# A mixture-of-experts kernel whose down projection goes from two fp32 instructions to three fp32r passes

### What does this kernel compute?

```python
x = x + 0.5 * ffn(layernorm(x))
x = x + attention(layernorm(x))     # 16 heads of 8, RMS norm of q and k, rope
x = x + 0.5 * ffn(layernorm(x))

def ffn(x):                         # 8 experts, top 2, inner size 176, one shared expert
    combine = top2_weights(softmax(x @ gate_w.T))
    g = einsum('th,ehi->eti', x, w_gate)
    u = einsum('th,ehi->eti', x, w_up)
    eo = einsum('eti,eih->eth', silu(g) * u, w_down)
    out = einsum('te,eth->th', combine, eo)
    return out + sigmoid(x @ shared_gate_w.T) * (silu(x @ sw_gate) * (x @ sw_up) @ sw_down)
```

### What was edited?

The down weights and the hidden activations are each held as a high and a low fp32r part, and the down projection becomes three passes. VectorE writes the product into the PSUM bank of the up projection; ScalarE rounds it to the high part, VectorE subtracts that from the product and has the low part. The hidden tiles are three deep and lie in `q_head`; the down projection comes three chunks behind the up projection; there are four up banks in e1 and three in e3. The down weights are rounded in the first norm phase too, into a new tile. In e3 the first three chunks' combine rows are loaded ahead of the attention sums, and the side work has new places and banks. The diff, cut:

```diff
+W_AFTER = (1, 2, 5)
...
-        wdown = sb("wdown", [P, CH, D])
+        wdown = [sb("wdown" + part, [P, CH, D], F32R) for part in ("_hi", "_lo")]
...
-                       weights=list(zip(raw_w, (wgate, wup), w_loaded, W_DMAS)),
-                       late=((loaded, 16 * 4), (w_loaded[2], 16 * W_DMAS[2])))
+                       weights=list(zip(raw_w, (wgate, wup, wdown), w_loaded, W_DMAS)),
+                       late=((loaded, 16 * 4),))
...
-                if 1 <= b < 1 + len(weights):
-                    raw, parts, arrived, dmas = weights[b - 1]
+                if len(weights) and b in W_AFTER:
+                    raw, parts, arrived, dmas = weights[W_AFTER.index(b)]
                     act.wait_ge(arrived, 16 * dmas)
                     act.activation(flat(parts[HI]), raw[:], ACT.Copy).then_inc(w_rounded, 1)
...
-    CW = 8
+    CW, HIDDENS, DOWN_AFTER = 8, BUFS, 3
...
-        hidden = tb("hidden", [P, 2, BLK])
+        hidden = [[room[i][:, m * SEQ // 2:(m + 1) * SEQ // 2].bitcast(F32R) for i in range(HIDDENS)] for m in (HI, LO)]
...
+        UPS = 4 if beside is None else 3
+        SIDE = (UP + 3, YT)
+        N = NB * CH
...
+            def up(n):
+                blk, c = divmod(n, CH)
+                cols, tokens = slice(c * P, (c + 1) * P), slice(blk * BLK, (blk + 1) * BLK)
+                if n >= 2:
+                    pe.wait_ge(product if (n - 2) % CH == CH - 1 else silued, n - 1)
+                for m, (wp, xp) in enumerate(PASSES):
+                    last = pe.matmul(ps[:, GATE + n % 2, :], wgate[wp][:, cols], xnT[xp][:, tokens],
+                                     start=(m == 0), stop=(m == len(PASSES) - 1))
+                last.then_inc(gated, 1)
+                if c == CH - 1:
+                    return
+                if n >= UPS:
+                    pe.wait_ge(hidden_ready, n - UPS + 1)
+                for m, (wp, xp) in enumerate(PASSES):
+                    last = pe.matmul(ps[:, UP + n % UPS, :], wup[wp][:, cols], xnT[xp][:, tokens],
+                                     start=(m == 0), stop=(m == len(PASSES) - 1))
+                last.then_inc(upped, 1)
+
+            def down(n):
+                blk, c = divmod(n, CH)
+                pe.wait_ge(hidden_ready, n + 1)
                 if c == 0:
                     pe.wait_ge(summed_kept, blk + PRIME)
-                pe.matmul(ps[:, Y, :], wdown[0:rows[c], c, :], hidden[0:rows[c], (par + c) % 2, :],
-                          start=(c == 0), stop=(c == CH - 1)).then_inc(downed, 1)
+                for m, (wp, hp) in enumerate(PASSES):
+                    last = pe.matmul(ps[:, Y, :], wdown[wp][0:rows[c], c, :], hidden[hp][n % HIDDENS][0:rows[c], :],
+                                     start=(c == 0 and m == 0), stop=(c == CH - 1 and m == len(PASSES) - 1))
+                last.then_inc(downed, 1)
...
+            for s in range(N + DOWN_AFTER + 1):
+                if s < N:
+                    up(s)
+                if DOWN_AFTER <= s < N + DOWN_AFTER:
+                    down(s - DOWN_AFTER)
+                if beside is not None:
+                    beside.beside_pe(pe, s, SIDE)
...
+            def high(n):
+                r = rows[n % CH]
+                act.wait_ge(product, n + 1)
+                if n >= HIDDENS:
+                    act.wait_ge(downed, n - HIDDENS + 1)
+                act.activation(hidden[HI][n % HIDDENS][0:r, :], ps[0:r, UP + n % UPS, :], ACT.Copy).then_inc(rounded, 1)
...
+                if 1 <= s < N + 1:
+                    high(s - 1)
...
-                dve.tensor_tensor(hidden[0:rows[c], i, :], part[0:rows[c], i, :], up, ALU.mult).then_inc(hidden_ready, 1)
+                dve.tensor_tensor(ps[0:rows[c], UP + n % UPS, :], part[0:rows[c], n % 2, :], up,
+                                  ALU.mult).then_inc(product, 1)
+
+            def low(n):
+                r = rows[n % CH]
+                dve.wait_ge(rounded, n + 1)
+                dve.tensor_tensor(hidden[LO][n % HIDDENS][0:r, :], ps[0:r, UP + n % UPS, :],
+                                  hidden[HI][n % HIDDENS][0:r, :].bitcast(F32), ALU.subtract).then_inc(hidden_ready, 1)
...
+            for s in range(N + DOWN_AFTER + 1 + TPB):
+                if s < N:
+                    multiply(s)
+                if 1 <= s < N + 1:
+                    low(s - 1)
...
                 if beside is not None:
-                    beside.beside_dve(dve, n, SIDE)
+                    beside.beside_dve(dve, s, SIDE)
...
-                sp.wait_ge(sums_stored, 16 * SUM_DMAS * BH + PRIME)
-                beside.load_sums(sp, 1)
                 sp.wait_ge(comb_stored, 16)
             for n in range(NB * CH):
+                if beside is not None and n == 3:
+                    sp.wait_ge(sums_stored, 16 * SUM_DMAS * BH + PRIME)
+                    beside.load_sums(sp, 1)
...
-        self.xn = kept("xn", [P, 2, TPB, D])
+        self.xn = self.oT[:].rearrange("p i (t d) -> p i t d", d=D)
...
-        if 41 <= at < 41 + BPS:
-            self.turn_comb(pe, at - 41, M + at - 41, BPS)
+        if 37 <= at < 37 + BPS:
+            self.turn_comb(pe, at - 37, M + at - 37, BPS)
...
+    TURNS = (19, 21, 26, 31)
...
```

More of the change, by code:

```diff
@@ L131, in build @@
             raw_w = [weights_ctx.enter_context(nc.sbuf_tensor("raw_" + w, [P, CH * P], F32))
-                     for w in ("wgate", "wup")] + [flat(wdown)]
+                     for w in ("wgate", "wup", "wdown")]
             w_loaded = [sem("ld_" + w) for w in ("wgate", "wup", "wdown")]
@@ L136, in build @@
             norm_phase(nc, sem, "n1", ps, x, stats, xnT, ident, gateT, logits,
-                       weights=list(zip(raw_w, (wgate, wup), w_loaded, W_DMAS)),
-                       late=((loaded, 16 * 4), (w_loaded[2], 16 * W_DMAS[2])))
+                       weights=list(zip(raw_w, (wgate, wup, wdown), w_loaded, W_DMAS)),
+                       late=((loaded, 16 * 4),))
         comb_stored = sem("r1_comb_stored")
         routing_phase(nc, sem, "r1", ps, logits, rank, ident, combT, comb_rows[0], comb_stored)
-        expert_phase(nc, sem, "e1", ps, x, xnT, wgate, wup, wdown, comb_rows[0], comb_stored, ident,
+        expert_phase(nc, sem, "e1", ps, x, xnT, wgate, wup, wdown, comb_rows[0], comb_stored, ident, q_head,
                      stats=stats)
@@ L162, in build @@
             expert_phase(nc, sem, "e3", ps, x, xnT, wgate, wup, wdown, comb_rows[1], late.comb_stored, ident,
-                         out_dram=out_dram, beside=late, sums_stored=sums_stored)
+                         q_head, out_dram=out_dram, beside=late, sums_stored=sums_stored)
 def load_phase(nc, sem, sb, g):
@@ L215, in _ @@
             assert full * P == E * I and (CH - full - 1) * P < I <= (CH - full) * P
-            down = raw_w[2].rearrange("p (c d) -> p c d", c=CH)
+            down = raw_w[2][:].rearrange("p (c d) -> p c d", c=CH)
             sp.dma_start(down[:, 0:full, :],
@@ L539, in _, with expert_phase @@
                 sp.dma_start(comb_rows[:, cols], combT[:, cols]).then_inc(comb_stored, 16)
-def expert_phase(nc, sem, tag, ps, x, xnT, wgate, wup, wdown, comb_rows, comb_stored, ident, stats=None,
+def expert_phase(nc, sem, tag, ps, x, xnT, wgate, wup, wdown, comb_rows, comb_stored, ident, room, stats=None,
                  out_dram=None, beside=None, sums_stored=None):
@@ L553, in expert_phase @@
     downed = sem(tag + "_downed")
+    product = sem(tag + "_product")
+    rounded = sem(tag + "_rounded")
     hidden_ready = sem(tag + "_hidden_ready")
@@ L578, in expert_phase @@
         part = tb("part", [P, 2, BLK])
-        hidden = tb("hidden", [P, 2, BLK])
+        hidden = [[room[i][:, m * SEQ // 2:(m + 1) * SEQ // 2].bitcast(F32R) for i in range(HIDDENS)] for m in (HI, LO)]
         yT = tb("yT", [P, BLK])
         block = tmp.enter_context(nc.Block())
[L582 to L588, removed]
+        GATE, UP, Y, YT = 0, 2, 6, 7
@@ L603, in down @@
-            def down(blk, par, c):
-                pe.wait_ge(hidden_ready, blk * CH + c + 1)
+            def up(n):
[15 more added lines that the diff above has]
+                last.then_inc(upped, 1)
@@ L605, in down @@
+            def down(n):
+                blk, c = divmod(n, CH)
+                pe.wait_ge(hidden_ready, n + 1)
                 if c == 0:
                     pe.wait_ge(summed_kept, blk + PRIME)
-                pe.matmul(ps[:, Y, :], wdown[0:rows[c], c, :], hidden[0:rows[c], (par + c) % 2, :],
-                          start=(c == 0), stop=(c == CH - 1)).then_inc(downed, 1)
[L610 to L624, removed]
-                    if beside is not None:
[L626 to L631, removed]
@@ L633, in _ @@
-            over_blocks(first, turn)
+                for m, (wp, hp) in enumerate(PASSES):
[9 more added lines that the diff above has]
+                    beside.beside_pe(pe, s, SIDE)
+                blk, c = divmod(s - DOWN_AFTER - 1, CH)
+                if c == CH - 1 and blk >= 0:
```

(156 more changed lines are left out.)

### What did one profiled run look like?

How to read it: one execution, slowest core, us unless ns; L and a number is a source line. 1 busy time by engine, 2 the same in 40 slices (tenths; PEclk the granted TensorE clock), 3 DMA queues, 4 the chain that set the end, 5 groups by cost and what they waited for, 6 DMA issues and landing times.

```text
span 1934.6 us, 36649 instructions
## 1 busy us (share of the span) xinstructions
PE 1817.1 (94%) x14715; PEld 712.1 (37%) x14715; DVE 1488.8 (77%) x1726; ACT 1336.3 (69%) x2500; POOL 336.5 (17%) x408
## 2 busy tenths in 40 slices
PE   4699997859999999999999999999999999799998
PEld 3466665711222222222222222222222223366665
DVE  6333334669999999999999999999999983255332
ACT  3222222613999999999999999999999987333222
POOL 3255551210000000000000000000000000144555
PEclk9799997856999999999999999999999998899999
DMA  4333330230001001001001001001001000523542
GB/s 115 97 109 115 109 113 1 73 107 1 20 21 37 20 21 37 19 20 37 20 20 36 21 20 35 22 20 34 23 20 33 24 28 2 105 96 101 118 121 73
DMA packets 66304, 98.76 MB, mean 51 GB/s; under 512 B 11995, under 2 KB 33312, under 8 KB 66116
## 3 DMA queue, kind: packets, MB, share of 16 engines
q1 hardware_dynamic: 61974, 94.32, 16.9%
q10 hardware_dynamic: 4160, 2.10, 0.4%
HBM read 84.94 MB, written 11.04 MB: 50 GB/s over the span
## 4 chain that ended last, share of the span: by engine, by line
PE 56%; ACT 14%; issue 3%; DVE 3%; POOL 2%; DMA 0%; SPq 0%; POOLq 0%; ACTq 0%; DVEq 0%
PE ps L1234 23%; PE ps L1224 21%; ACT at_prob L1161 13%; PE ps L599 5%; PE ps L607 3%; DVE at_mx L1294 3%; POOL e_part L671 2%; PE ps L1206 1%; ACT at_sums L1168 1%; PE ps L1388 0%; PE ps L1403 0%; DMA e_cw<-comb_rows 0%; PE ps L1219 0%; PE ps L1457 0%; PE ps L1473 0%
## 5 line engine op out<-in xcount | busy, mean ns | idle before, releaser
L1294 DVE TENSOR_REDUCE at_mx<-ps 128x1 f32<-128x1024 f32 x1024 | 1166.2, 1218 | 9.6 <-PE ps L1206 7.6
L1161 ACT ACTIVATE at_prob<-ps 128x512 f32<-128x512 f32 x2048 | 1098.1, 596 | 76.4 <-PE ps L1224 30.8
L1234 PE MATMUL ps<-at_prob,vals 128*32 128x256 f32 x8192 | 657.3, 392 | 13.4 <-ACT at_sums L1168 13.4
L1206 PE MATMUL ps<-k_head,q_head 48*128 48x512 bf16 x2048 | 638.9, 392 | 21.3 <-PEq L793 14.4
L1224 PE MATMUL ps<-q_head,k_head 51*128 51x512 bf16 x1924 | 584.6, 383 | 2.8 <-ACT at_prob L1161 2.8
L694 DVE TENSOR_TENSOR e_hidden<-e_part,ps 128x512 f32<-128x512 f32 (+1 forms) x208 | 143.0, 688 | 318.7 <-POOL e_part L671 314.2
L643 ACT ACTIVATE e_silu<-ps 128x512 f32<-128x512 f32 (+1 forms) x208 | 124.1, 597 | 340.0 <-PE ps L599 339.9
L671 POOL TENSOR_TENSOR e_part<-e_silu,e_cw 128x512 f32<-128x512 f32 (+1 forms) x208 | 265.1, 1275 | 343.7 <-ACT e_silu L643 221.6
L1234 PEld LDWEIGHTS ps<-at_prob,vals 128*32 128x32 f32 x8192 | 162.3, 108 | 429.2 <-ACT at_prob L1161 409.2
L1224 PEld LDWEIGHTS ps<-q_head,k_head 51*128 51x128 bf16 x1924 | 117.4, 93 | 404.5 <-ACT at_prob L1161 385.8
L607 PE MATMUL ps<-e_hidden,wdown 128*128 128x512 f32 (+1 forms) x416 | 214.8, 598 | 2.0 <-DVE e_hidden L694 2.0
(11 more groups left out here) (223 smaller groups left out, 934.2 us busy)
## 6 DMA issues: line engine op xcount, KB each, us to landing
e_cw<-comb_rows SPq DMA_DIRECT2D x80, 256.0 KB, 3.2
e_cw<-comb_rows SPq DMA_DIRECT2D x32, 224.0 KB, 3.0
e_cw<-comb_rows SPq DMA_DIRECT2D x32, 192.0 KB, 3.0
q_head<-q_rows SPq DMA_DIRECT2D x64, 96.0 KB
k_head<-k_rows SPq DMA_DIRECT2D x64, 96.0 KB
e_cw<-comb_rows SPq DMA_DIRECT2D x32, 160.0 KB, 2.7
e_cw<-comb_rows SPq DMA_DIRECT2D x48, 96.0 KB, 2.5
e_cw<-comb_rows SPq DMA_DIRECT2D x32, 128.0 KB, 2.9
```

The source lines that it names most:

```text
L1161: act.activation(prob[:, g % PROBS, c, :], ps[:, S + bank(i, g, c, last), :], ACT.Exp).then_inc(exped, 1)
L1206: one = pe.matmul(ps[:, at, :], q[i][HALF:HALF + KR, (j // CHUNKS) * P:(j // CHUNKS + 1) * P], k[i][HALF:HALF + KR, c * BLK:(c + 1) * BLK] ...
L1234: done_one = pe.matmul(ps[32 * j:32 * j + 32, O, half * HALF_BLK:(half + 1) * HALF_BLK], vals[i][:, g, :], prob[:, g % PROBS, 2 * half + j ...
L1294: dve.tensor_reduce(mx[i][:, j // 2, j % 2:j % 2 + 1], ps[:, at:at + 2, :].rearrange("p a t -> p (a t)"), AX.X, ALU.max).then_inc(max_redu ...
```

### How fast was the old version?

| | |
|---|---|
| profiled execution | 1936.38 us, its span 1934.6 us |
| TensorE busy | 1817.1 us, 94% of the span |
| VectorE, ScalarE, GpSimd busy | 77%, 69%, 17% |
| TensorE clock granted, mean of the span | 0.957 |
| 200 to 300 us (inside e1) | TensorE 100.00 us busy, VectorE 35.83, ScalarE 28.69, GpSimd 56.03; clock 1.00 |
| 1800 to 1935 us (inside e3) | TensorE 129.41 us busy, VectorE 42.82, ScalarE 36.90, GpSimd 72.90; clock 0.99 |
| one instruction of a chunk, mean | silu (L643) 597 ns, combine weight (L671) 1275 ns, product (L694) 688 ns |

### What did the forecast say?

The prediction took TensorE to set the pace where the change acts. It summed 33 + 3 - 6 - 2.6 - 2 to about 25 us, plus some from looser waits, for 1910 us, range 1899 to 1924.

### What happened to the run time?

Run time went down by 1.4%.

The changed kernel took 1909.4 us (median of 4 runs, 1906.07 to 1911.37), the kernel before 1937.83 us (4 runs). The ratio is 0.9859, with a 95% interval of 0.9842 to 0.9876. The profiled execution after took 1911.37 us with a span of 1909.6 us; before, the span was 1934.6 us, so the two traces differ by 25.0 us.

A forecast was written before the change was run, and what follows sets the result against it.

The forecast's parts named there:

- TensorE sets the pace: In both expert phases, three fp32r passes instead of the fp32 pair save 0.16 us for each of 208 chunks, about 33 us.
- stay below the pitch: Per expert chunk, ScalarE has 1.2, VectorE 1.38, GpSimd 1.27 us of work against 2.08; VectorE's subtraction runs beside GpSimd.
- Combine rows ahead of the attention sums: At the start of the third phase, this load order takes about 3 us off a wait of 6.91 us.
- VectorE's side work: In the third phase, long pieces of routing work on VectorE hold up the in-order subtraction, an estimated cost of 6 us.
- Phase ends: The ends of the expert phases grow by 1.3 us each, 2.6 us in the sum.
- The third weight's rounding: Rounding the down weights on GpSimd, in the first norm phase, costs 2 us.
- looser waits: Some further gain on top of the sum of about 25 us, with no place or size of its own given.
- The rival: Third phase: VectorE's longer chain with three up banks stalls TensorE 0.35 us every chunk, giving 1946 us; chance of slower 0.03.

The follow-up runs named there:

- e1: Not a run: the kernel's first expert phase, from 67.08 to 310.92 us in the kernel before; an undisturbed block went from 29.27 to 27.13 us.
- e3: Not a run: the kernel's last expert phase, the prediction's third phase; its first block went from 54.82 to 51.78 us, its fourth from 31.07 to 34.23.

### Why was the prediction right?

The kernel became 28.4 us faster by the medians (1937.83 to 1909.4 us) and 25.0 us by the two traces. The cause is the price of the down projection on TensorE. In the changed kernel a pass starts 0.23 us after the one before it, and the three take 0.68 us where the fp32 pair took 0.85. With the fp32 matmul put back into the new schedule the kernel took 1939.3 us; with three passes put into the old schedule (the activation's remainder left out) it took 1902.4 us. The new schedule with its extra work gains nothing by itself. The Trainium skill (Perfetto Trace Analysis, Engine Utilization) halves TensorE's rate for FP32_LOW_HIGH; the traces agree, if that names each of the two instructions of an fp32 matmul: 0.85 us for the two, 0.425 each, against 0.23.

Point by point, with the terms of the predicted sum:

- TensorE sets the pace and gives 0.16 us per chunk, 33 us in all. The chunk in the middle of a block gave 0.20 us (2.24 to 2.04), but an undisturbed block of 13 chunks (one with no side work beside it) only 2.13 where 13 x 0.20 is 2.6, because part is lost at the block's end. Sixteen blocks, eight in e1, the first expert phase, and eight in e3, the last, make 34.1 us.
- ScalarE, VectorE and GpSimd stay below the pitch (the time from one chunk to the next), and VectorE's subtraction doesn't take turns with GpSimd. Held: TensorE was busy for 27.07 us of an undisturbed block's 27.13, and the subtraction took 0.69 us beside a GpSimd instruction of 1.29. The Trainium skill (SBUF — State Buffer, SBUF: two separate sides) has a port pair that VectorE takes from GpSimd only in a two-port mode or with two inputs in SBUF; product and subtraction have one input in PSUM, and the trace agrees.
- Combine rows ahead of the attention sums save 3 us. With the old order put back, the first block of e3 took 2.70 us longer in one execution, uncertain by about 1 us.
- VectorE's side work costs 6 us. Blocks two to four of e3 saved 1.33 us instead of 3 x 2.13, so 5.1 were lost. Nearly all of it lies in the fourth block (31.07 to 34.23 us, against a gain of 2.13), where TensorE waited 4.1 us for the subtraction; without the subtraction that block took 29.39.
- Phase ends grow by 1.3 us each. The last blocks saved 0.49 and 0.52 us instead of 2.13, so 1.6 each. The size came out, but by luck, for the sum counted no clock: in the changed kernel's trace TensorE's granted clock was 0.50 in the last passes of both phases, where the kernel before ran them at 1.00. In another execution with the same program at that place, e3's last passes ran at 1.00 and the last block took 27.78 us, 2.36 less than before: at the full clock the end of e3 did not grow.
- The third weight's rounding costs 2 us at the start. It was 0.77: e1 began at 67.85 us instead of 67.08, and at 67.10 to 68.37 in the four other kernels with this rounding. This term was too large.
- "Some" from looser waits did not appear in the traces. It was the other way: of the 2.13 us of a block the first blocks lost 0.8 us (e1) and 1.8 us (e3, beside what the loads gave), which the sum lacked.

Together: 34.1 + 2.7 - 5.1 - 3.3 - 0.8 - 2.6 is 25.0, the difference of the two spans, with the 0.1 of attention inside the rounding. The predicted sum of about 25 had the same large terms; that the errors of the small ones cancelled is luck. The forecast of 1910 us counted about 2 us of looser waits on top and met the median of 1909.4, but the 3.4 us between the two traces' difference and the medians' are not itemised; the executions of the changed kernel alone spread over 5.3 us (1906.07 to 1911.37).

The rival was that VectorE's longer chain, with three up banks in e3, would stall TensorE 0.35 us in every chunk there; a block of e3 would then take about 31.7 us (27.13 + 13 x 0.35). Undisturbed blocks take 27.11 to 27.16 us with the subtraction and without it. The rival is real only where VectorE has other work to do, and there it took mostly one block in sixteen.

### What carries over to other kernels?

Read the price of a matmul from the distance between starts, and multiply by the blocks where nothing else runs: that carried this sum. Here an added instruction on an engine with room cost nothing in an undisturbed block, but it was paid where the pipeline fills and wherever its engine had side work in the same queue: without the subtraction the busiest block was 4.8 us shorter, the first blocks 3.1 and 3.0 us and the last ones 2.8 and 2.4 us, part of it TensorE's clock and not the instruction itself. So when a stage is added, ask about the first block, the last block and the busiest block, one by one.

### What did the runs show of the hardware that was not expected?

Routing instructions of 0.29 us, with both inputs in SBUF, take over a microsecond when they begin just after a GpSimd multiplication. The changed kernel's timeline:

```profile
1763.88 1.29 POOL L674 TENSOR_TENSOR e_part<-e_silu,e_cw 128x512 f32<-128x512 f32 x1 [1.23 <-ACT e_silu L644]
1763.99 1.33 DVE L1532 SCALAR_TENSOR_TENSOR at_wide<-at_wide 128x128 f32<-128x128 f32 x1
```

It begins 0.11 us after GpSimd's and ends 0.15 us after it; in the routing before e3, with no GpSimd instruction beside it, the same line took 0.29 us (at 1629.87 us). A reduction with one input, begun at 1767.52 us, 0.27 us into a GpSimd multiplication, took 0.29 us as ever. The Trainium skill (SBUF — State Buffer, SBUF: two separate sides) tells of an exclusive lock that is held for the whole instruction; the trace agrees. This lengthens the time between VectorE's subtractions in the fourth block of e3; no run here took it away by itself.

The wait for the first down projection of e1 cost more than its length. In the changed kernel TensorE waited 3.46 us, and the granted clock then fell (windows; the figure before the last two is the clock):

```profile
77.00:78.50 1.50, 1.47 (x6) 1.25 (x7) 1.29 (x2) 1.09 (x3) 1.07 (x2) 0.97 0.89 157
78.50:81.60 3.10, 3.10 (x9) 2.32 (x9) 2.05 (x4) 1.21 (x3) 1.67 (x2) 0.50 1.01 147
81.60:85.00 3.40, 3.40 (x16) 2.83 (x15) 1.16 (x3) 1.66 (x3) 1.29 (x1) 0.97 0.98 158
```

That is 3.1 us at the lower level of 1.2 GHz, with 9 matmuls where the next 3.4 us have 16. Without the subtraction the wait was 1.99 us and the passes after it followed each other after 0.23 us, the spacing of the full clock. The length of the wait alone does not decide: at the end of e3 a wait of 1.17 us was followed by 0.50 in one execution, and one of 1.18 us in the same program by 1.00 in another. Why some waits are followed by the lower level and others not stays open.

The part from the first q/k/v matmul to e3 took 1334.5 to 1335.1 us in four of the traces, but 1329.8 and 1330.2 us in the two kernels that left the remainder out (three passes in the old schedule, and the changed kernel without the subtraction), though its instructions are the same. The granted clock in the first 30 us of this part was 0.93 and 0.92 there, and 0.73 to 0.84 in the other four. The cause is not shown. These 4 to 5 us are in the times of those two kernels; the block lengths above don't contain them.
